# Projections earlier in the attention row, and VectorE's small operations at other positions

### What is the reference?

```python
x = x + _L0_attn_a_ref(_layernorm(x), ...)   # rows picked by a router are replaced by mirrored ones
x = x + _L0_ffn_ref(_layernorm(x), ...)      # 8 experts, hard routing by argmax of the logits
x = x + _L0_attn_b_ref(_layernorm(x), L0_attn_b_w_qkv, L0_attn_b_w_out)
x = x + _L0_ffn_ref(_layernorm(x), ...)

def _L0_attn_b_ref(x, w_qkv, w_out):         # 16 heads of 8 features
    ...
    q = _rope(q)
    k = _rope(k)
    scores = jnp.einsum('blhd,bmhd->bhlm', q, k) * scale
    attn = jax.nn.softmax(scores, axis=-1)
    out = jnp.einsum('bhlm,bmhd->blhd', attn, v).reshape(B, L, D)
    return jnp.einsum('bld,ed->ble', out, w_out)
```

### What was edited?

The projections of the queries and keys and what goes ahead of them move two steps earlier in a turn, the projection of the values four steps. The last transposition of outputs and its readers move one step later. Both halves of the transposed maxima now go through `p_a`. On VectorE the residual moves from position 32 to 34, the statistics of the second norm from 34 to 36, those of the first from 38 to 28, the norm's steps from 42 to 40, the splitting of the first half's maxima from 32 to 35, the first five steps of routing from 41 to 55 and its last four from 0 to 5.

```diff
 def split_out(b, part):
-    dve.tensor_copy(neg_t[part][:], (p_ab, p_bb)[part][0:PARTS * 8, 0:L]).then_inc(negT_ready, 1)
+    dve.tensor_copy(neg_t[part][:], p_ab[0:PARTS * 8, 0:L]).then_inc(negT_ready, 1)
...
 # VectorE, a row's turn
-if s == 8 and valid(c - 1):
-    residual(b - 1, 1 - par, half - (1 - par))
-if s == 2 and valid(c - 1):
+if s == 3 and valid(c - 1):
     weight_sums(b - 1, NG - 1)
...
-if s == 2 and valid(c - 1):
+if s == 3 and valid(c - 1):
     normalise(b - 1, NG - 1)
...
 at = TPB * s + j
-if at < PLACE - 5 and valid(c - 3):
-    place(b - 3, 1 - par, at + 5)
+if at == 34 and valid(c - 1):
+    residual(b - 1, 1 - par, half - (1 - par))
+if 0 <= at - 5 < PLACE - 5 and valid(c - 3):
+    place(b - 3, 1 - par, at)
 if at < SPLIT_STEPS and valid(c):
     split(b, 1, at)
-if 0 <= at - 41 < 5 and valid(c - 2):
-    place(b - 2, par, at - 41)
-if 0 <= at - 34 < TPB and valid(c - 1):
+if 0 <= at - 55 < 5 and valid(c - 2):
+    place(b - 2, par, at - 55)
+if 0 <= at - 36 < TPB and valid(c - 1):
     # statistics of the second norm, from 34 to 36
-if 0 <= at - 38 < TPB and valid(c + 3):
+if 0 <= at - 28 < TPB and valid(c + 3):
     # statistics of the first norm, from 38 to 28
-if 0 <= at - 42 < NORM_STEPS and (valid(c - 1) or valid(c + 3)):
-    norms(b, at - 42)
-if 0 <= at - 8 * TPB < SPLIT_STEPS and valid(c + 1):
-    split(b + 1, 0, at - 8 * TPB)
+if 0 <= at - 40 < NORM_STEPS and (valid(c - 1) or valid(c + 3)):
+    norms(b, at - 40)
+if 0 <= at - 35 < SPLIT_STEPS and valid(c + 1):
+    split(b + 1, 0, at - 35)
...
 # ScalarE, a row's turn
-if s == 3 and valid(c + 2):      # hn_t
+if s == 1 and valid(c + 2):
-if s == 4 and valid(c - 1):      # on_t
+if s == 5 and valid(c - 1):
-if s in (4, 5, 6, 7) and valid(c + 2):
-    projected(b + 2, s - 4)
+if s in (2, 3, 4, 5) and valid(c + 2):
+    projected(b + 2, s - 2)
-if s == 11 and valid(c + 2):
+if s == 7 and valid(c + 2):
     projected(b + 2, 4)
...
 # TensorE
 def turn_maxima(b, part):
-    shared("ab"[part], (negT_ready, 2 * b + part + 1))
+    shared("a", (negT_ready, 2 * b + part + 1))
     for j in range(TPB):
-        last = pe.transpose((p_ab, p_bb)[part][0:PARTS * 8, j * P:(j + 1) * P],
+        last = pe.transpose(p_ab[0:PARTS * 8, j * P:(j + 1) * P],
...
 # TensorE, a row's turn, at j == 3
-if s == 1 and valid(c - 1):
+if s == 2 and valid(c - 1):
     turn_out(b - 1, NG - 1)
-if s == 2 and valid(c + 2):
+if s == 0 and valid(c + 2):
     turn_hn(b + 2)
-if s == 3 and valid(c - 1):
+if s == 4 and valid(c - 1):
     turn_on(b - 1)
-if s in (3, 4, 5, 6) and valid(c + 2):
-    project(b + 2, s - 3)
+if s in (1, 2, 3, 4) and valid(c + 2):
+    project(b + 2, s - 1)
...
-if s == 10 and valid(c + 2):
+if s == 6 and valid(c + 2):
     project(b + 2, 4)
```

More of the change, by code:

```diff
@@ L1197, in row @@
                                         split(b, 1, at)
-                                    if 0 <= at - 41 < 5 and valid(c - 2):
-                                        place(b - 2, par, at - 41)
-                                    if 0 <= at - 34 < TPB and valid(c - 1):
-                                        if at == 34:
+                                    if 0 <= at - 55 < 5 and valid(c - 2):
+                                        place(b - 2, par, at - 55)
+                                    if 0 <= at - 36 < TPB and valid(c - 1):
+                                        if at == 36:
@@ L1202, in row @@
                                             dve.wait_ge(y_ready, b)
-                                        statistics(b, TPB, image[1 - par][:, :, D:2 * D], at - 34).then_inc(x3_stats, 1)
-                                    if 0 <= at - 38 < TPB and valid(c + 3):
-                                        if at == 38:
+                                        statistics(b, TPB, image[1 - par][:, :, D:2 * D], at - 36).then_inc(x3_stats, 1)
+                                    if 0 <= at - 28 < TPB and valid(c + 3):
+                                        if at == 28:
@@ L1206, in row @@
                                             dve.wait_ge(xb_in[1 - par], 16 * ((b + 3) // 2) + 16)
-                                        statistics(b, 0, xb[1 - par], at - 38).then_inc(xb_stats, 1)
-                                    if 0 <= at - 42 < NORM_STEPS and (valid(c - 1) or valid(c + 3)):
-                                        norms(b, at - 42)
-                                    if 0 <= at - 8 * TPB < SPLIT_STEPS and valid(c + 1):
-                                        split(b + 1, 0, at - 8 * TPB)
+                                        statistics(b, 0, xb[1 - par], at - 28).then_inc(xb_stats, 1)
```

### What does the profiler show before the change?

How to read it: one execution, slowest core, us unless ns; L and a number is a source line. 1 busy time by engine, 2 the same in 40 slices (tenths; PEclk the granted TensorE clock), 3 DMA queues, 4 the chain that set the end, 5 groups by cost and what they waited for, 6 DMA issues and landing times. The chain is left out here.

```text
span 1599.7 us, 32921 instructions
## 1 busy us (share of the span) xinstructions
PE 1240.3 (78%) x8239; PEld 632.8 (40%) x8240; DVE 1174.0 (73%) x3361; ACT 900.3 (56%) x2005; POOL 652.2 (41%) x766
## 2 busy tenths in 40 slices
PE   5046199952578888888988988988988988847997
PEld 5045199951112222223223223223222222227997
DVE  6897266646599777887897897897888898135664
ACT  4167055530027666766766766766756767714654
POOL 4137545533124323533443443443534531053554
PEclk8555599985559998988998998998989999968999
DMA  7022333321223133133133133133123130022332
GB/s 224 14 85 93 112 97 102 102 64 31 35 61 69 35 51 68 40 60 69 37 74 72 32 72 65 44 67 67 45 57 72 40 66 7 21 66 84 104 100 70
DMA packets 92186, 107.03 MB, mean 67 GB/s; under 512 B 12523, under 2 KB 77348, under 8 KB 92068
## 3 DMA queue, kind: packets, MB, share of 16 engines
q1 hardware_dynamic: 80064, 78.27, 21.9%
q0 software_dynamic: 10752, 26.30, 4.9%
q10 hardware_dynamic: 1252, 1.08, 0.3%
HBM read 61.74 MB, written 43.07 MB: 66 GB/s over the span
## 5 line engine op out<-in xcount | busy, mean ns | idle before, releaser
L1105 DVE TENSOR_REDUCE neg<-p_max 128x1 f32<-128x512 f32 x1024 | 671.1, 680 | 157.2 <-PE p_max L1341 154.4
L1248 ACT ACTIVATE prob<-p_s 128x512 f32<-128x512 f32 x1024 | 564.5, 598 | 310.0 <-PE p_s L1313 302.4
L1341 PE MATMUL p_max<-k_t,q_t 48*128 48x512 bf16 x1024 | 355.9, 416 | 120.1 <-DVE neg L1105 82.6
L1313 PE MATMUL p_s<-q_t,k_t 64*128 64x512 bf16 x1024 | 349.7, 403 | 22.8 <-ACT prob L1248 19.9
L1327 PE MATMUL p_o<-prob,val 128*32 128x512 f32 x2048 | 293.8, 647 | 5.8 <-ACT o_t L1254 4.8
L782 ACT ACTIVATE hid<-p_hid,pack 128x128 f32<-128x128 f32 x576 | 164.6, 368 | 177.3 <-PE p_hid L742 177.3
L1341 PEld LDWEIGHTS p_max<-k_t,q_t 48*128 48x128 bf16 x1024 | 72.5, 95 | 472.8 <-DVE neg L1105 413.0
L751 PE MATMUL p_res<-w_sb,hid 128*128 x1152 | 154.9, 278 | 1.1 <-DVE res L709 1.1
L742 PE MATMUL p_hid<-xn_t,w_blk 128*128 128x128 f32 x1152 | 155.7, 279 | 0.1
L697 DVE COPY w_blk<-w_sb 128x512 f32 x144 | 61.6, 428 | 121.1 <-PE p_hid L742 85.3
L742 PEld LDWEIGHTS p_hid<-xn_t,w_blk 128*128 128x128 f32 x1152 | 143.6, 196 | 0.3 <-issue 0.3
(11 more groups left out here) (231 smaller groups left out, 1619.8 us busy)
## 6 DMA issues: line engine op xcount, KB each, us to landing
x_blk<-sorted SPq DMA_DIRECT2D x144, 128.5 KB, 2.0
kept<-parts SPq DMA_DIRECT2D x32, 384.0 KB, 3.6
q_t<-kept SPq DMA_DIRECT2D x192, 64.0 KB
k_t<-kept SPq DMA_DIRECT2D x192, 64.0 KB
xb<-x SPq DMA_DIRECT2D x16, 256.0 KB, 3.2
xr<-x SPq DMA_DIRECT2D x16, 256.0 KB, 2.9
q_t<-neg_t SPq DMA_DIRECT2D x192, 4.0 KB
sorted<-pads SPq DMA_DIRECT2D x2, 1028.0 KB, 7.0
```

The source lines that it names most:

```text
L1105: dve.tensor_reduce(neg[:, j, 2 * g + a:2 * g + a + 1], max_bank(n)[:], AX.X, ALU.max, negate=True)\
L1248: act.activation(prob[s % 2][:, k, :], p_s[k % 2][:], ACT.Exp, scale=SCALE)\
L1313: pe.matmul(p_s[k % 2][:], k_t[b % 3][rows, h // 2, t * P:(t + 1) * P], q_t[b % 3][rows, h // 2, :], start=True, stop=True).then_inc(s_don ...
L1341: pe.matmul(max_bank(n)[:], q_t[b % 3][rows, g, j * P:(j + 1) * P], k_t[b % 3][rows, g, :], start=True, stop=True).then_inc(max_done, 1)
```

### How fast was the old version?

| what | value |
|---|---|
| time, median of 3 | 1595.54 us |
| the profiled execution's own time | 1601.6 us |
| its span | 1599.7 us |
| TensorE matmul busy | 1240.3 us, 78% |
| VectorE busy | 1174.0 us, 73% |
| ScalarE busy | 900.3 us, 56% |
| GpSimd busy | 652.2 us, 41% |
| VectorE: 1024 maxima of 128 x 512 | 671.1 us, 680 ns each |
| mean granted TensorE clock | 0.852 of full speed |

### What was predicted before the run?

TensorE and VectorE in lockstep were taken to set the attention's steps, with at most 5.1 us a row to gain. Terms 0.9 + 0.65 + 1.0 - 0.7 gave 1.85 us a row, 30 us in all: 1566 us, range 1538 to 1594.

### Did it help?

Faster: a run takes 4.5% less time than it did.

The changed kernel takes 1517.26 us, the median of 4 runs from 1513.89 to 1518.75, beside 1587.3 us (1578.57 to 1601.87, 4 runs) for the kernel before: a ratio of 0.9547, 95% interval 0.9459 to 0.9635. That is 70 us less, more than twice the 30 us of the prediction, and outside its range. Ratios are of fast executions alone, and one trace, that of the run with only the copy and the splitting moved, is of a slow one, 1587.9 us beside that kernel's median of 1573.9. The trace of the kernel before is of an execution of 1601.6 us, 14 us above its median, so the two traces compared first lie 85 us apart, and what they show for each turn is somewhat more than the 70 us of the medians.

A forecast was written before the change was run, and what follows sets the result against it.

The forecast's parts named there:

- The rotation's stretching of VectorE's operations: While GpSimd rotates, VectorE's small operations are stretched, losing some 1.8 us a row; half, 0.9 us, counted as gained.
- The bound: In the attention's 16 rows, TensorE idles 53.3 us behind maxima in 640 us; 5.1 us a row is the most gainable.
- the sum of 1.85 us a turn: Net gain per attention row: 0.9 + 0.65 + 1.0 - 0.7 us, 30 us in all.
- The turn's length, 61.5 us: Attention rows follow each other every 61.5 us, the distance between the same two subtractions on VectorE.
- The rotation, to start some 7.7 us earlier: GpSimd's rotation starts two steps, about 7.7 us, earlier, though the scatter issued first may hold it.
- the first term: Less stretching of VectorE's small operations during GpSimd's rotation: half of some 1.8 us, 0.9 us a row.
- The value projection's wait for the routing's reading of its bank: On TensorE the value projection no longer waits for this reading: 6.5 us over 10 waits, 0.65 us a row gained.
- Two new waits for PSUM banks: Transposed output's bank wanted as it is copied; transposed maxima share the token counts' bank: together 0.7 us a row lost.
- The projections in steps with less of VectorE's work: Projections fall into steps where VectorE splits, and routing leaves the crowded middle: estimated gain 1.0 us of the 5.1.

### Why was the prediction wrong?

The kernel took 1517.26 us, a ratio of 0.9547, where 1566 us was forecast. The main cause is that the queries and keys are projected two steps earlier in a turn. (A turn is the stretch in which the attention does one batch row's worth of all its work.) GpSimd's rotation of them then ends 32.3 us into a turn instead of 36.5, and three things follow. VectorE's small operations on SBUF hardly stand behind GpSimd's any more: VectorE is busy 47.5 us a turn instead of 50.9 with the same instructions. TensorE, which waits for VectorE's maxima, no longer idles 3.1 us out of 4.2 there, and its clock, which before fell to 1.2 GHz once in each turn, stays at 2.4 GHz (a mean of 1.00 over eleven turns instead of 0.92). And the keys are back sooner for the next row. A turn takes 54.1 us instead of 59.9. With all moves on TensorE and ScalarE kept and VectorE's operations back at their old positions, the kernel had the whole gain (1528.07 us, ratio 0.9529). With seven more additions on GpSimd behind the rotation of the changed kernel, and nothing else, most of it was gone (1585.26 us, ratio 0.9928).

Point by point:

- **The rotation's stretching of VectorE's operations, of which half, 0.9 us a turn, was to come back.** The mechanism was right and its size was the first miss: 3.4 us of VectorE a turn came back. The prediction priced a copy (1.27 us, now 0.28) and one subtraction (0.93 us, now 0.17) at 1.8 us together and halved that; of these two alone 1.75 us came back. It left out the cast between them (0.72 us, now 0.24), a second subtraction (0.52 us, now 0.17), and the cast at the turn's start, which took 1.09 us beside GpSimd's normalisation and takes 0.17 us now (that one isn't decisive: with VectorE's operations back at their old positions it still took 1.04 us, and the kernel was as fast).
- **The bound: TensorE's idle time behind the maxima, 5.1 us a turn, was taken as the most that can be given back, with its busy time as fixed.** This is the step that failed. In the traces the turn became 5.8 us shorter (the medians' 70 us are 4.4 us for each of the 16 rows, so they alone would not break the bound), and more than half of that is not idle time, because busy time is not fixed: the same 3656 matmuls of eleven turns took 577.9 us before and 544.4 us after. Of the 5.8 us, 3.0 are this and 2.7 are idle time. The clock was absent from the sum of 1.85 us a turn, though the clock row of the profile's page before had dips throughout the attention. The idle time, 2.7 us, would by itself be nearer to the 1.85 us. In the kernel before, turns with about 13.7 us at 1.2 GHz took 61.6 us and those with 3.4 us about 57.9 us. Twelve needless products a turn, placed where TensorE idled in the kernel before, raised the clock from 0.92 to 0.97 and made it 1.3% faster (ratio 0.9874, interval 0.9802 to 0.9946).
- **The turn's length, 61.5 us.** That was read from one turn of the longer kind; the mean of eleven was 59.9.
- **The rotation, to start some 7.7 us earlier unless the scatter of routed rows, behind later routing steps, holds it.** It does hold it: the rotation starts 4.3 us earlier (14.0 us into a turn instead of 18.3), and with VectorE's operations, the routing's steps among them, back at their old positions it starts at 11.6 us, a hold of 2.4 us. No cost of it is seen: that kernel, without the hold, was no faster (ratio 0.9529 beside 0.9547). The hold was the reason given for halving the first term, and that halving was wrong.
- **The value projection's wait for the routing's reading of its bank, 0.65 us, was to go.** Right; it is no longer among TensorE's waits.
- **Two new waits for PSUM banks, 0.7 us together.** Right in size, though only one of the two came, for the transposed maxima, which wait for the token counts' reading, 9.9 us over 12 turns, 0.8 us each. For the transposed output no wait is listed.
- **The projections in steps with less of VectorE's work, 1.0 us.** Not seen by itself. With GpSimd's rotation alone held to about its old time, or a little later, and everything else of the change kept, the kernel took 1589.18 us (ratio 0.9900), so with the rotation late the rest of the change was worth about 1%; how much it gives when nothing else binds wasn't tried.

A limit that the prediction didn't name is what made the projections, and not VectorE's positions, the part that counts. The rotated queries and keys are written out in two transfers and read back in 24 before the next row's maxima. With only VectorE's copy and splitting moved out of the rotation in the kernel before, VectorE's time was as low as in the changed kernel (47.7 us a turn), but TensorE waited 25.3 us over 12 turns for the keys, and the ratio was only 0.9788. With only these transfers of the changed kernel held back to about their old start, the ratio was 0.9800. In the kernel before, this limit was nearly hidden behind the stretching (one wait for the keys, 2.6 us, in 690 us); earlier projections move both.

How the 70 us split between the two limits can't be told as a sum: either one, put back, takes more than half of the gain, since each alone keeps a turn at about 57 to 59 us. Nor is the stretching's direct cost told apart from that of the clock behind it. Which of VectorE's moves are of any use was not tested one by one.

On the stretching, the rows show this: casts and two-input subtractions in SBUF are stretched; the maximum, which reads PSUM, is not (0.68 us in either case), nor are the norm's statistics, with one input in SBUF (0.28 us in either case). The Trainium skill, page "SBUF — State Buffer", section "Who interferes with whom", has VectorE's casts and copies in their two-port modes, and its operations with two SBUF inputs, blocked until a GpSimd instruction under way that reads SBUF has ended, while one with a single SBUF input outside of those modes isn't. The traces agree: in the kernel before, a copy, a cast and a subtraction of 1.27, 0.72 and 0.93 us each ended 0.03 to 0.04 us after GpSimd's operation did, and beside the needless additions of 1.27 us a cast and a subtraction of 0.17 us took 0.70 and 0.73 us.

### What carries over to other kernels?

When an engine off the critical path moves, ask two things of the one that waits for it and of the one that shares memory with it: whose small operations stand in its way now, and what leaves with its results. Two limits of nearly equal length hide each other, so taking one away shows little; look for a move that shortens both, as an earlier start of the chain's head does. And count TensorE's clock: an idle stretch behind a slower engine is paid twice where the granted clock falls after it, so a bound taken from idle time alone can be too low.

### What did the runs show of the hardware?

- In the kernel before, the clock fell from 2.4 to 1.2 GHz behind two waits of 2.05 and 1.06 us with a little work between them, and the 13.2 us shown behind it ran at 0.50 of full speed although TensorE was busy for 12.75 of them. In the next turn, behind waits of 2.04 and 1.07 us, it was down for 3.4 us.
- Twelve products of 128 x 512 a turn that compute nothing new made the kernel 1.3% faster.
- GpSimd additions of 1.27 us each, with no reader and no other engine waiting for them, cost about 4.6 us a turn (58.7 beside 54.1): small VectorE operations took 0.70 to 0.76 us beside them, and the mean clock of TensorE fell from 1.00 to 0.94.
- A stretched VectorE operation ended 0.03 to 0.04 us after the GpSimd operation that it stood behind, in the three cases read.
